# Two head pairs in one step of an attention loop, with the values written over their own scores

### What does this kernel compute?

```python
def _L0_xattn_ref(q_in, k_in, v_in, key_mask, ...):      # q_in = layernorm(x), k_in = v_in = ctx
    qw = (q_in @ Wq + bq).reshape(B, M, 16, 64)           # B = 4, M = 2048, 128 keys, 16 heads
    kw = (k_in @ Wk + bk).reshape(B, N, 16, 64)
    vw = (v_in @ Wv + bv).reshape(B, N, 16, 64)
    a = jnp.einsum('bmhd,bnhd->bhmn', qw, kw) / jnp.sqrt(jnp.float32(64))
    a = jax.nn.softmax(jnp.where(key_mask[:, None, None, :], a, -jnp.inf), axis=-1)
    o = jnp.einsum('bhmn,bnhd->bmhd', a, vw).reshape(B, M, 1024)
    return o @ Wo + bo
...
x = x + _L0_xattn_ref(_layernorm(x), ctx, ctx, mask, ...)
x = x + _L0_ffn_ref(_layernorm(x), W_r, W_k, W_v, mu_r, mu_k)   # r = sigmoid(xr @ W_r); r * (relu(xk @ W_k)**2 @ W_v)
```

### What was edited?

One loop step now handles the two units a, a+1: guard(a+2), scores(a), scores(a+1), guard(a+3), query(a+4), values(a), query(a+5), values(a+1), transposed maxima, output, (two transposes of x in two steps of four), output. The banks are now `pu[0]`, `pu[1]` (scores, and then the values of the same unit over them), `pa` (queries, the guard of even units, maxima, transposes of x) and `pb` (outputs, the guard of odd units). So scores(s) wait for the division of unit s-2, guard(a+2) waits for the low half of query a+3 and of the transposed x in `pa`, and guard(a+3) waits for the residual adds that read `pb`. Exponentials have two buffers, the reciprocal lies in the slot of `o32`, the scratch of the division in that of `o_h`. Outputs follow by 4 units instead of 5; the layernorm of the next tile is gathered in every fourth step; the last four units and the hand-over to part 3 are written out. The instructions of each engine are the same in kind and number.

```diff
@@ -36,9 +36,7 @@
 T3 = N3 // P
 TPB3 = S // N3
 GROUP = 2
-AHEAD = 3
 QRING = 4
-OUT_LAG = 5
...
-        e32, e_l = both_types("e32", "e_l", [P, 2, TOK])
-        e_h = sb("e_h", [P, 2, TOK], F32R)
-        inv0, res0 = sb("inv0", [P, TOK]), sb("res0", [P, TOK])
+        e32, e_l = both_types("e32", "e_l", [P, 2, 2, TOK])
+        e_h = sb("e_h", [P, 2, 2, TOK], F32R)
         at["o"] = here()
         o32, o_l = both_types("o32", "o_l", [P, PAIRS, TOK])
-        o_h = sb("o_h", [P, PAIRS, TOK], F32R)
+        res0, o_h = both_types("res0", "o_h", [P, PAIRS, TOK])
...
-        pq, py = bank("pq"), bank("py")
-        psc, px, pg = two_banks("psc"), two_banks("px"), two_banks("pg")
+        pu = [two_banks("pu0"), two_banks("pu1")]
+        pa, pb = two_banks("pa"), two_banks("pb")
...
-        x_banks_first = [px[:, 0, :], px[:, 1, :], py[:, :], psc[:, 0, :]]
-        x_banks = [psc[:, c % 2, :] for c in range(DC)]
-        y_banks_last = [psc[:, 0, :], psc[:, 1, :], pq[:, :], py[:, :]]
-        ffn = part3(nc, t, d, ctx, at, pt=[pg[:, 1, :], pg[:, 0, :], px[:, 0, :], px[:, 1, :]],
-                    pr=[pq[:, :], py[:, :], psc[:, 0, :], psc[:, 1, :]],
-                    wbanks=[pq[:, :], pg[:, 0, :], pg[:, 1, :]] * 2 + [pq[:, :], pg[:, 0, :]] +
-                           [pg[:, 1, :], pg[:, 0, :], psc[:, 0, :], psc[:, 1, :]])
...
+        x_banks_first = [pa[:, 0, :], pa[:, 1, :], pb[:, 0, :], pb[:, 1, :]]
+        y_banks_last = [pb[:, 0, :], pb[:, 1, :], pu[0][:, 0, :], pu[0][:, 1, :]]
+        ffn = part3(nc, t, d, ctx, at, pt=[pa[:, 1, :], pa[:, 0, :], pu[1][:, 0, :], pu[1][:, 1, :]],
+                    pr=[pb[:, 0, :], pb[:, 1, :], pu[0][:, 0, :], pu[0][:, 1, :]],
+                    wbanks=[pa[:, 1, :], pa[:, 0, :]] * 5 + [pu[0][:, 0, :], pu[0][:, 1, :]])
...
-                    if u:
-                        pe.wait_ge(ql_done, u)
...
-                def guard(u):
+                def guard(u, to):
                     n, p = place(u)
                     if opens_batch(p, n):
                         pe.wait_ge(k_in[p // (PAIRS // 2)], 16 * KK * (n // TPB + 1))
-                    if u:
-                        pe.wait_ge(max_done, u)
                     pe.wait_ge(qh_done, u + 1)
                     for j in range(TT):
                         w = slice(j * P, (j + 1) * P)
                         for h in range(2):
                             r = slice(h * DH, (h + 1) * DH)
-                            last = nc.tensor.matmul(pg[:, h, w], q_h[r, u % QRING, w], k_h[r, p, :], start=True, stop=True)
+                            last = nc.tensor.matmul(to[:, h, w], q_h[r, u % QRING, w], k_h[r, p, :], start=True, stop=True)
...
-                    if x_chunks(s - 1):
-                        pe.wait_ge(xl_done, DC * (place(s - 1)[0] + 1) + x_chunks(s - 1)[-1] + 1)
-                    if s % GROUP == 0:
-                        pe.wait_ge(maxt_done, s // GROUP + 1)
-                    if s:
-                        pe.wait_ge(exp_done, s)
+                    pe.wait_ge(maxt_done, s // GROUP + 1)
+                    if s >= 2:
+                        pe.wait_ge(o_done, s - 1)
...
-                    if s:
-                        pe.wait_ge(o_done, s)
                     pe.wait_ge(exp_done, s + 1)
+                    to, at = pu[s % 2], s % 2
...
-                    for c in part:
+                    for c in range(TT):
                         c8 = half * TT + c
-                        last = split_passes(nc, to, o_h[:, c8, w], o_l[:, c8, w],
+                        last = split_passes(nc, pb[:, i % 2, :], o_h[:, c8, w], o_l[:, c8, w],
                                             t["wo_h"][:, c8, :], t["wo_l"][:, c8, :], c == 0, c == TT - 1)
-                    if part[-1] == TT - 1:
-                        last.then_inc(y_mm, 1)
+                    last.then_inc(y_mm, 1)
...
-                for s in range(-AHEAD, UNITS + OUT_LAG - TT):
-                    T, p = place(s)
-                    if s == 0:
-                        pe.wait_ge(pick_set, 2)
-                        pe.wait_ge(v_set, 2)
-                        pe.wait_ge(xl_done, DC)
-                    if 0 <= s < UNITS:
-                        scores(s)
-                    u = s + AHEAD - 1
-                    if 0 <= u < UNITS:
-                        before = maxima_group(s - 1)
-                        if before is not None:
-                            pe.wait_ge(maxt_done, before + 1)
-                        guard(u)
-                    if s + AHEAD < UNITS:
-                        query(s + AHEAD)
-                    i = output_at(s)
-                    if i is not None:
-                        if i:
-                            pe.wait_ge(x1_done, i)
-                        output(i, py[:, :], range(TT // 2))
-                    for c in x_chunks(s):
-                        pe.wait_ge(exp_done, s + 1)
-                        transposes(T + 1, c)
-                    if s == UNITS:
-                        weight(7)
-                    if i is not None:
-                        output(i, py[:, :], range(TT // 2, TT))
-                    for n in weights_at.get(s, ()):
-                        if n == 0:
-                            pe.wait_ge(ql_done, UNITS)
-                        if n == 1:
-                            pe.wait_ge(max_done, UNITS)
-                            pe.wait_ge(maxt_done, UNITS // GROUP)
-                        weight(n)
-                    g = maxima_group(s)
-                    if g is not None:
-                        max_transpose(g)
-                    if 0 <= s < UNITS:
-                        values(s)
-                pe.wait_ge(exp_done, UNITS)
+                pe.wait_ge(pick_set, 2)
+                pe.wait_ge(v_set, 2)
+                pe.wait_ge(xl_done, DC)
+
+                for m in range(-2, STEPS - 2):
+                    a, c, e = 2 * m, 2 * m + 2, 2 * m + 4
+                    T, chunks = x_chunks(m)
+                    if m >= -1:
+                        pe.wait_ge(ql_done, c + 2)
+                        if m >= 0:
+                            pe.wait_ge(maxt_done, m + 1)
+                        before, done = x_chunks(m - 1)
+                        if done:
+                            pe.wait_ge(xl_done, DC * before + done[-1] + 1)
+                        guard(c, pa)
+                    if m >= 0:
+                        scores(a)
+                        scores(a + 1)
+                    if m >= -1:
+                        if outputs_at(m - 1):
+                            pe.wait_ge(x1_done, outputs_at(m - 1)[-1] + 1)
+                        guard(c + 1, pb)
+                        pe.wait_ge(max_done, c + 1)
+                    query(e)
+                    if m >= 0:
+                        values(a)
+                    query(e + 1)
+                    if m >= 0:
+                        values(a + 1)
+                    if m >= -1:
+                        pe.wait_ge(ql_done, e + 1)
+                        max_transpose(m + 1)
+                    outputs = outputs_at(m)
+                    if outputs:
+                        output(outputs[0])
+                    for n in chunks:
+                        if n % 2 == 0:
+                            pe.wait_ge(maxt_done, m + 2)
+                        else:
+                            pe.wait_ge(ql_done, e + 2)
+                        transposes(T, n)
+                    if outputs:
+                        output(outputs[1])
+
+                y = outputs_at(STEPS - 2) + outputs_at(STEPS - 1)
+                a = UNITS - 4
+                pe.wait_ge(ql_done, UNITS)
+                pe.wait_ge(maxt_done, STEPS - 1)
+                guard(a + 2, pa)
+                scores(a)
+                scores(a + 1)
+                pe.wait_ge(x1_done, y[0])
+                guard(a + 3, pb)
+                pe.wait_ge(max_done, a + 3)
+                weight(0)
+                weight(1)
+                pe.wait_ge(max_done, UNITS)
+                output(y[0])
...
                     act.wait_ge(s_mm, s + 1)
-                    if s:
-                        act.wait_ge(pv_mm, s)
+                    if s >= 2:
+                        act.wait_ge(pv_mm, s - 1)
                     for e in (e32, e_h):
-                        last = nc.scalar.activation(e[:, :, :], psc[:, :, :], ACT.Exp, bias=t["mask_bias"][:, b:b + 1], scale=SCALE)
+                        last = nc.scalar.activation(e[:, s % 2, :, :], pu[s % 2][:, :, :], ACT.Exp, bias=t["mask_bias"][:, b:b + 1], scale=SCALE)
                     last.then_inc(exp_done, 1)
 
                 def sum_inverse_seed(s):
-                    if s:
-                        act.wait_ge(norm_step, 2 * s)
+                    inv, px = o32[:, s % PAIRS, :], pu[s % 2]
+                    if s >= PAIRS:
+                        act.wait_ge(y_mm, (s - PAIRS) // TT * TT + TT)
                     act.wait_ge(pv_mm, s + 1)
```

(241 more changed lines are left out.)

105 lines of the change are left out of this document (19 added, 86 removed).

### Where does the old version spend its time?

One profiled execution on the slowest core, in us unless ns is written; L12 is line 12 of the kernel. 1 busy time (PEld: TensorE's weight loads), 2 busy tenths in 40 slices (PEclk: granted clock), 3 DMA queues, 4 the chain that ended last, 5 costly groups with the idle time before them and its releaser, 6 DMA issues. The chain is left out here.

```text
span 1833.4 us, 24430 instructions
## 1 busy us (share of the span) xinstructions
PE 1786.5 (97%) x9232; PEld 1429.9 (78%) x9232; DVE 1347.3 (73%) x2067; ACT 1092.3 (60%) x1611; POOL 783.6 (43%) x608
## 2 busy tenths in 40 slices
PE   7789999999999999999999999989999999999999
PEld 6567777777777777777777777767788888888887
DVE  5677777777777777777777777677788778778855
ACT  5376676666766666766767667655545445444542
POOL 4254544445455455444454454542323233233332
PEclk9899999999999999999999999999999999999999
DMA  9600111311201311011032011221111211211201
GB/s 316 211 24 18 53 36 40 94 45 41 70 18 52 92 30 64 29 47 64 31 86 70 18 52 47 75 87 69 47 47 62 76 47 46 92 47 46 69 24 46
DMA packets 84229, 115.82 MB, mean 63 GB/s; under 512 B 24080, under 2 KB 32656, under 8 KB 84112
## 3 DMA queue, kind: packets, MB, share of 16 engines
q1 hardware_dynamic: 78464, 105.87, 17.7%
q10 hardware_dynamic: 5648, 8.39, 1.2%
HBM read 72.30 MB, written 41.94 MB: 62 GB/s over the span
## 5 line engine op out<-in xcount | busy, mean ns | idle before, releaser
L794 POOL TENSOR_TENSOR e_l<-e,e_h 128x512 fp32r<-128x512 f32 x256 | 325.8, 1295 | 598.0 <-ACT e_h L733 598.0
L853 DVE TENSOR_TENSOR res<-px,inv 64x512 f32<-64x512 f32 x128 | 88.9, 695 | 269.6 <-ACT inv L743 269.5
L51 PE MATMUL pq<-x_h,wq_h 128*128 128x512 f32 x512 | 215.0, 420 | 1.7 <-DVE x_l L837 1.7
L51 PE MATMUL py<-wo_h,o_h 128*128 128x512 f32 x500 | 201.2, 402 | 2.1 <-DVE xr L871 2.1
L52 PE MATMUL pq<-x_l,wq_h 128*128 128x512 f32 x512 | 201.1, 393 | 0.0
L53 PE MATMUL pq<-x_h,wq_l 128*128 128x512 f32 x512 | 200.5, 392 | 0.0
L52 PE MATMUL py<-wo_l,o_h 128*128 128x512 f32 x500 | 198.2, 396 | 0.0
L53 PE MATMUL py<-wo_h,o_l 128*128 128x512 f32 x500 | 197.9, 396 | 0.0
L740 ACT ACTIVATE inv<-px 64x512 f32<-64x512 f32 x128 | 75.9, 593 | 182.0 <-PE px L617 182.0
L798 POOL TENSOR_TENSOR o_l<-o,o_h 128x512 fp32r<-128x512 f32 x128 | 166.4, 1300 | 13.6 <-ACT o_h L747 13.6
L848 DVE TENSOR_REDUCE nmax<-pg 128x8 fp32r<-128x1024 f32 x128 | 157.0, 1227 | 7.6 <-PE pg L579 3.7
(11 more groups left out here) (223 smaller groups left out, 4618.8 us busy)
## 6 DMA issues: line engine op xcount, KB each, us to landing
rows<-in_x_dram SPq DMA_DIRECT2D x16, 1024.0 KB, 5.8
xr<-in_x_dram SPq DMA_DIRECT2D x64, 256.0 KB, 2.9
x_scratch<-xr SPq DMA_DIRECT2D x64, 256.0 KB, 2.0
out_dram<-res SPq DMA_DIRECT2D x15, 1024.0 KB, 5.2
x<-x_scratch SPq DMA_DIRECT2D x12, 1024.0 KB, 7.8
rows<-x_scratch SPq DMA_DIRECT2D x4, 1024.0 KB, 7.3
wraw<-in_L_xattn_Wk_dram SPq DMA_DIRECT2D x2, 1024.0 KB, 10.3
wraw<-in_L_xattn_Wv_dram SPq DMA_DIRECT2D x2, 1024.0 KB, 8.2
```

The source lines that it names most:

```text
L51: nc.tensor.matmul(out, w_h, x_h, start=first, stop=False)
L794: nc.gpsimd.tensor_tensor(e_l[:, h, :], e32[:, h, :], e_h[:, h, :], ALU.subtract).then_inc(el_done, 1)
L853: nc.vector.tensor_tensor(res0[DH:P, :], px[DH:P, 0, :], inv0[DH:P, :], ALU.mult)
```

### How long did it take before?

| | |
|---|---|
| median of 3 runs | 1834.53 us (1832.84 to 1835.14) |
| the profiled execution | 1835.24 us, span 1833.4 us |
| busy: PE, DVE, ACT, POOL | 97%, 73%, 60%, 43% |
| 120 to 1100 us (inside part 2) | PE busy in 178.91 of 180 us, then in 200.00 of every 200 |
| 1100 to 1300 us (end of part 2, hand-over to part 3) | PE busy in 189.58 of 200 us |
| mean granted clock | 0.994 |
| ScalarE, mean of one | exponential of 128x1024 1099 and 1106 ns; logarithm 593 and 591, its exponential 632; q_h 690; o_h 633; nmax_t 595 |
| VectorE, mean of one | maxima 1227 ns; q_l 742; the division's five steps 695, 683, 700, 683, 695; residual 683 |
| GpSimd, mean of one | e_l 1296 ns (two in a unit), o_l 1300 |

### What did the forecast say?

TensorE was taken to bound the loop through part 2. From 1834.5 us, minus 19 saved, plus 30 of waits and 4 for the first steps, rounded down to 1846 us; 8 times in 10 between 1817 and 1872.

### Did it help?

New time over old: 1.0266, so slower.

The changed kernel takes 1882.79 us (median of 4 runs, 1882.05 to 1884.49) where the kernel before takes 1834.37; the ratio is 1.0266, with a 95% interval of 1.0249 to 1.0284. It is 48 us slower; the forecast was 1846 with a range up to 1872.

A forecast was written before the change was run, and what follows sets the result against it.

The forecast's parts named there:

- fewer changes between products over 64 rows and over 128: Part 2 on TensorE: one visit to 64-row products per step instead of two, about 0.3 us each, saves some 19 us.
- The guard waits 0.5 us for x_l: Two steps of four: two x_l of 0.69 us stand behind the division, delaying the next guard some 0.5 us each.
- The layernorm gathered in the fourth of the four steps of a tile: Fourth step: statistics delay the division by 0.9 us, normalisations on ScalarE delay the next exponentials; some 0.95 us.
- Waits overlap: Sum of saving and added waits in part 2: rounded down to 1846 us, since part of the waits overlap.
- The first steps, without outputs: Start of the loop: no outputs to fill the first steps, 4 us added.
- the hand-over nothing: Hand-over to part 3: nothing added, because the kernel before had 10 us of idle time there too.
- The other side: Loop steps: under-counted slack absorbs short waits, only the saving stays, about 1818 us; faster by over 0.2% given 0.30.

### Why the forecast had the direction right and the size wrong

The forecast was slower by some 12 us (1846 us, in a range up to 1872); the kernel became 48 us slower (1882.79 against 1834.37 us). **The main cause: in two steps of four of each tile, TensorE's first product of the next step (the guard, into the banks `pa`) waits for VectorE to make the two x_l, low halves of the transposed x, out of the same banks, and VectorE comes to them only behind the second division of the step. With the x_l left out the kernel took 1848.7 us, 34 us less.** In the trace TensorE idles 1.1 us each time, 28 times, some 31 us. The forecast had this wait at 0.5 us.

Point by point:

- *TensorE bounds the loop, and fewer changes between products over 64 rows and over 128 save 0.3 us a step, 19 us in all.* Right in kind, too small in size. The third step of a tile, which waits for nothing, takes 17.24 us where a pair without transposes took 17.60 to 17.66, so 0.4 us, some 25 us over 64 steps; with one visit more put back into a step, the same step took 17.69. The forecast added up only what the first products' gaps and records showed. The Trainium skill says in "TensorEngine Tiling (Array Packing)", Key Properties, that changing the tiling mode drains TensorE. The trace agrees: 0.32 us instead of 0.23 ahead of the first 64-row product, and a first record of 0.50 instead of 0.39 behind the last.
- *The guard waits 0.5 us for x_l, twice a tile.* The mechanism was found, the term was mis-sized: each wait is 1.1 us, 1.18 beyond the pace. This is the step that failed. What the forecast lacked is that GpSimd's o_l of the first unit now runs at the very time of the second division, whose middle step then takes 1.2 to 1.3 us instead of 0.69. With o_l moved behind the division that step was at 694 ns on average, both steps were 0.57 us shorter, and the kernel took 1865.8 us, 17 us less; the 0.6 us of wait left are about what was forecast. In the third step the same collision costs nothing, since no x_l follows. The Trainium skill says in "SBUF — State Buffer", Who interferes with whom, that a VectorE instruction with two SBUF inputs contends with a GpSimd instruction that reads SBUF, and that the order of issue decides which of two such instructions blocks. The trace agrees: the middle step, the only one with both inputs in SBUF, started at 861.90 while o_l ran until 862.56 and ended at 863.10, 0.54 us behind it; the steps that read one input from PSUM stayed at 0.68 to 0.70 us.
- *The layernorm gathered in the fourth of the four steps of a tile costs 0.95 us a tile.* A little too large, and one cause beside it was not counted. With the layernorm left out the first step of a tile fell from 20.20 to 19.46 us, the tile by 0.74, and the kernel took 1871.5 us, 11 us less. Not in the forecast at all was GpSimd's addition of the output bias ahead of the e_l, for which the values of the fourth step wait. With the bias added behind the e_l the fourth step fell by 0.64 us, the first rose by 0.45, and the kernel took 1876.7 us, 6 us less. Together the fourth and first steps lose 0.79 (18.04 against 17.25) and 0.86 us (20.20 against 19.34), 1.65 us a tile.
- *Waits overlap, so the sum is rounded down.* The terms gave 1849.5 us, rounded down to 1846. That was unfounded where it mattered. The x_l wait overlaps with nothing: with it taken away, the wait for the maxima stayed at 6.6 us. Some waits do pass on, as the one for the e_l did to the maxima (0.45 of 0.64 us).
- *The first steps, without outputs, cost 4 us; the hand-over nothing.* The first term is mis-sized too. The scores of tile 1 begin 17.7 us later. About 6 us of that is work moved and not lost: one query projection, one output projection and one guard that the kernel before does behind the scores of the last tile (24 products at 0.23 us and a guard at 0.5, an estimate). That leaves about 12 us where 4 were forecast. In the first two steps of the loop TensorE is busy in 12.51 of 19 us and 15.53 of 22 us (before in 12.59 of 16 and 14.15 of 17), so it idles 6.7 us longer; 4.2 us of each step are again the wait for x_l, with no outputs to shorten it. Behind these gaps the granted clock is 0.50, and products run at half pace from 112.95 to about 118.8 and from 134.84 to 139.25 us, which costs about 5 us (an estimate: half of these 10.3 us). The end of part 2, from the last tile to the first product of part 3, gained 9.8 us, of which the same 6 are work moved, and the first tile of part 3 lost 3.4; neither was in the sum.
- *The other side: the short waits vanish in slack and only the saving stays, 1818 us.* (1834.5 - 19 is 1815.5, and 1819.5 with the first steps.) They didn't vanish. But with the causes of the waits taken away (x_l, layernorm, the two GpSimd orders) the kernel took 1824.8 us, 0.5% below the kernel before (ratio 0.9936 to 0.9969), though with less work for VectorE and ScalarE than that kernel has. So the saving is real and was outbid.

The sum for a tile, from the measured steps: four steps save 4 x 0.4 = 1.6 us; the first two wait 2 x 1.2 = 2.4 for x_l; layernorm and bias cost 1.65; together +2.5, measured 74.85 - 72.29 = +2.56. Over 14 tiles that is 35.9 us; 17.7 at the start, 3.4 in part 3 and -9.8 at the end of part 2 make the 47 us between the two spans. The forecast's own terms give -1.2 + 1.0 + 0.95 = +0.75 us for a tile; 1.4 of the 1.8 us between that and the measured +2.56 are the x_l.

Left open: why the end of part 2 got some 4 us shorter beyond the work moved; it was not tried. The first group of products of part 3 takes 13.4 us instead of 11.0, and the trace puts four waits into it that the kernel before doesn't have, three for VectorE (mk_l, a low half) and one for ScalarE (rl). No run took them away.

### What carries over to other kernels?

When the loop's bounding engine is full and a second engine has room only on average, put that engine's instructions in a line behind the last result of the step and add them up against the bounding engine's work until it needs them: here 1.1 us missing in two of four steps of 19 us cost 34 us in all. Here the banks `pa` are shared between the guard and the x_l, and that tied the next step to VectorE. And before merging two units into a step, look at which GpSimd and VectorE instructions come to run side by side: a mean in the profile before holds only for the pairing before (here 700 ns became 902).

### What did the runs show of the hardware?

- VectorE's scalar_tensor_tensor of 128x512 fp32 with both inputs in SBUF took 0.69 us alone and mostly 1.20 to 1.28 us (45 of 48 records) beside a GpSimd subtraction of 1.28 us that started before it. In the changed kernel 48 of its 128 records were over 0.9 us, with GpSimd's subtraction held back behind the division one (0.98 us).
- A visit to products over 64 rows between products over 128 cost TensorE 0.45 us where one was added to a step, and 0.4 by the comparison of the two kernels.
- Behind an idle stretch of 4.2 us at the start of the attention loop, products of 512 columns started every 0.43 us instead of 0.23 (113.83 to 117.35 us; granted clock 0.50 from 113 to 118 us). With gaps of 1.1 us inside the loop, twice in 75 us, the granted clock was 1.00 from 200 to 1200 us.
